# Cross-attention and a mixture of experts: five dense units first, the reload on one queue, the last unit added last

## What was changed

The units run as 5 dense, 4 sparse and 3 dense ones. The inversion stands behind step 9, no longer 10, and `row_of` behind step 11, no longer 12. SyncE alone reloads the scattered rows, in four transfers; POOL multiplies the first choices by their gates and ACT the second ones. VectorE adds both halves by 128x512 operations, and the last unit's output behind them, in 128x128 operations, with a store for each two tiles.

```diff
-FIRST_UNITS = [(e, h) for h in range(HALVES) for e in range(3)]
+FIRST_UNITS = [(0, 0), (1, 0), (2, 0), (0, 1), (1, 1)]
 SPARSE_EXPERTS = [3, 4, 5, 6]
-LAST_UNITS = [(7, h) for h in range(HALVES)]
+LAST_UNITS = [(2, 1), (7, 0), (7, 1)]
...
-        ... ROWS_AT, ROOT_AT, GATES_AT, KEPT_AT = 5, 6, 7, 8, 12, 13, 16, 17
-        TANH_AT, SQUARE_AT, PLACE_AT, INVERT_AT = 11, 15, 6, 10
+        ... ROWS_AT, ROOT_AT, GATES_AT, KEPT_AT = 5, 6, 7, 8, 11, 13, 16, 17
+        TANH_AT, SQUARE_AT, PLACE_AT, INVERT_AT = 11, 15, 6, 9
...
-        TURN_AT = {max(KEPT_AT - 1 + 2 * m, HCH * (m + 1)): m for m in range(UNITS - 1)}
+        TURN_AT = {max(KEPT_AT - 2 + 2 * m, HCH * (m + 1)): m for m in range(UNITS - 1)}
+        OUT_TILES = [(0, HT), (HT, HT + 2), (HT + 2, TILES)]
... sync
             for h in range(HALVES):
                 tt = slice(h * HT, (h + 1) * HT)
-                sp.dma_start(mixed[:, 0, tt, :], mixed_v[0, :, tt, :]).then_inc(mixed_loaded[h], 16)
-            for h in range(HALVES):
-                tt = slice(h * HT, (h + 1) * HT)
-                sp.wait_ge(out_half, h + 1)
-                sp.dma_start(out_v[:, tt, :], X1[:, tt, :]).then_inc(stored, 16)
+                for c in range(TOP_K):
+                    sp.dma_start(mixed[:, c, tt, :], mixed_v[c, :, tt, :]).then_inc(mixed_loaded[c][h], 16)
+            for n, (a, b) in enumerate(OUT_TILES):
+                sp.wait_ge(out_ready, n + 1)
+                sp.dma_start(out_v[:, a:b, :], X1[:, a:b, :]).then_inc(stored, 16)
... gpsimd, behind the last scatter
+            pool.wait_ge(gates_done, 1)
+            for h in range(HALVES):
+                pool.wait_ge(mixed_loaded[0][h], 16)
+                for t in range(h * HT, (h + 1) * HT):
+                    last = nc.gpsimd.tensor_scalar(mixed[:, 0, t, :], mixed[:, 0, t, :], gate_of[:, 0, t:t + 1], 1.0,
+                                                   ALU.mult, ALU.mult)
+                last.then_inc(mixed_pool_gated, 1)
... scalar, at the end
-            copy_out(UNITS - 1)
-            for i in range(SPARSE):
-                act.wait_ge(mixed_done[i], 16 * SLOT_CHUNKS)
-            for h in range(HALVES):
-                tt = slice(h * HT, (h + 1) * HT)
-                act.dma_start(mixed[:, 1, tt, :], mixed_v[1, :, tt, :]).then_inc(mixed_loaded[h], 16)
             act.wait_ge(gates_done, 1)
             for h in range(HALVES):
-                act.wait_ge(mixed_loaded[h], 16 * TOP_K)
+                act.wait_ge(mixed_loaded[1][h], 16)
                 for t in range(h * HT, (h + 1) * HT):
                     last = nc.scalar.activation(mixed[:, 1, t, :], mixed[:, 1, t, :], ACT.Copy,
                                                 scale=gate_of[:, 1, t:t + 1])
                 last.then_inc(mixed_gated, 1)
+            copy_out(UNITS - 1)
... vector
             def add_mixed(h):
-                dve.wait_ge(gates_done, 1)
-                dve.wait_ge(mixed_loaded[h], 16 * TOP_K)
-                dve.wait_ge(y_used, UNITS - HALVES + h + 1)
-                for t in range(h * HT, (h + 1) * HT):
-                    last = nc.vector.scalar_tensor_tensor(
-                        out=X1[:, t, :], in0=mixed[:, 0, t, :], scalar=gate_of[:, 0, t:t + 1],
-                        in1=X1[:, t, :], op0=ALU.mult, op1=ALU.add)
-                last.then_inc(mixed_first, 1)
+                tt = slice(h * HT, (h + 1) * HT)
+                dve.wait_ge(y_used, UNITS - 1)
+                dve.wait_ge(mixed_pool_gated, h + 1)
+                nc.vector.tensor_tensor(X1[:, tt, :], X1[:, tt, :], mixed[:, 0, tt, :], ALU.add)\
+                    .then_inc(mixed_first, 1)
                 dve.wait_ge(mixed_first, h + 1)
                 dve.wait_ge(mixed_gated, h + 1)
-                tt = slice(h * HT, (h + 1) * HT)
-                nc.vector.tensor_tensor(X1[:, tt, :], X1[:, tt, :], mixed[:, 1, tt, :], ALU.add).then_inc(out_half, 1)
+                nc.vector.tensor_tensor(X1[:, tt, :], X1[:, tt, :], mixed[:, 1, tt, :], ALU.add)\
+                    .then_inc((out_ready, mixed_added)[h], 1)
+
+            def combine_last():
+                m = UNITS - 1
+                dve.wait_ge(mixed_added, 1)
+                turned_y = y_turn_bank.rearrange("p (t e) -> p t e", e=EMB)
+                for j in range(HT):
+                    t = half_of(m) * HT + j
+                    at = t * EXPERTS + expert_of(m)
+                    dve.wait_ge(y_turned, m + 1)
+                    last = nc.vector.scalar_tensor_tensor(
+                        out=X1[:, t, :], in0=turned_y[:, j, :], scalar=gate[:, at:at + 1], in1=X1[:, t, :],
+                        op0=ALU.mult, op1=ALU.add)
+                    if j % 2 == 1:
+                        last.then_inc(out_ready, 1)
...
-            combine(UNITS - 1)
             for h in range(HALVES):
                 add_mixed(h)
+            combine_last()
```

More of the change, by code:

```diff
@@ L236, in xattn_moe @@
             "xe_turned xe_hi_done xe_done y_out y_turned y_used")
-        mixed_gated, mixed_first, out_half, stored = sems("mixed_gated mixed_first out_half stored")
+        mixed_gated, mixed_pool_gated, mixed_first, mixed_added, out_ready, stored = sems(
+            "mixed_gated mixed_pool_gated mixed_first mixed_added out_ready stored")
         mixed_done = sems(" ".join(f"mixed_done{i}" for i in range(SPARSE)))
-        mixed_loaded = sems("mixed_loaded0 mixed_loaded1")
+        mixed_loaded = [sems("mixed_loaded00 mixed_loaded01"), sems("mixed_loaded10 mixed_loaded11")]
         x_rows = nc.dram_tensor("x_rows", (ROWS + P, EMB), f32, kind="Internal").ap()
@@ L247, in xattn_moe @@
         w2_v = w2.rearrange("e (c p) d -> p e c d", p=P)
-        CHOICE_AT, SECOND_AT, SPOTS_AT, CHUNKS_AT, ROWS_AT, ROOT_AT, GATES_AT, KEPT_AT = 5, 6, 7, 8, 12, 13, 16, 17
-        TANH_AT, SQUARE_AT, PLACE_AT, INVERT_AT = 11, 15, 6, 10
+        CHOICE_AT, SECOND_AT, SPOTS_AT, CHUNKS_AT, ROWS_AT, ROOT_AT, GATES_AT, KEPT_AT = 5, 6, 7, 8, 11, 13, 16, 17
+        TANH_AT, SQUARE_AT, PLACE_AT, INVERT_AT = 11, 15, 6, 9
         WARM_UP = 7
@@ L376, in _ @@
                 tt = slice(h * HT, (h + 1) * HT)
-                sp.dma_start(mixed[:, 0, tt, :], mixed_v[0, :, tt, :]).then_inc(mixed_loaded[h], 16)
-            for h in range(HALVES):
-                tt = slice(h * HT, (h + 1) * HT)
-                sp.wait_ge(out_half, h + 1)
-                sp.dma_start(out_v[:, tt, :], X1[:, tt, :]).then_inc(stored, 16)
-            sp.wait_ge(stored, 16 * HALVES)
+                for c in range(TOP_K):
[3 more added lines that the diff above has]
+                sp.dma_start(out_v[:, a:b, :], X1[:, a:b, :]).then_inc(stored, 16)
+            sp.wait_ge(stored, 16 * len(OUT_TILES))
         @block.gpsimd
```

## The computation

```python
x = x + xattn(layernorm(x), ctx)
xt = layernorm(x).reshape(T, d)
gates = softmax(xt @ Wg)
idx1, idx2 = first and second choice of each token
w1, w2 = gate1 / (gate1 + gate2 + 1e-9), gate2 / (gate1 + gate2 + 1e-9)
pos1, pos2 = position of the token in its expert's list      # kept if < C = 512
xe[idx, pos] = xt                                            # rows of each expert
ye = gelu(xe @ W1 + b1) @ W2 + b2
x = x + ye[idx1, pos1] * (w1 * keep1) + ye[idx2, pos2] * (w2 * keep2)
```

## Where the time went without the edit

| what | value |
| --- | --- |
| median of 3 runs | 147.04 us |
| the profiled execution's own time | 147.27 us |
| its span | 145.5 us |
| busy: PE, DVE, ACT, POOL | 124.7, 107.5, 89.2, 92.8 us |
| PE busy between 80 and 132 us, granted clock | 52.0 of 52 us, 1.00 |
| PE busy between 137 and 145.5 us | 0.09 us |
| turns of the last three outputs start (chain, timeline) | 119.36, 125.39, 131.49 us |
| POOL, 128x128 with a factor for each partition: xn, xrow | 446 ns, 806 ns each |
| POOL, one indirect gather: mean, gap to the next | 1,010 to 1,052 ns, 0.30 us |

### Its profile

How to read it: one execution, slowest core, us unless ns; L and a number is a source line. 1 busy time by engine, 2 the same in 40 slices (tenths; PEclk the granted TensorE clock), 3 DMA queues, 4 the chain that set the end, 5 groups by cost and what they waited for, 6 DMA issues and landing times.

```text
span 145.5 us, 2957 instructions
## 1 busy us (share of the span) xinstructions
PE 124.7 (86%) x1053; PEld 96.5 (66%) x1053; DVE 107.5 (74%) x234; ACT 89.2 (61%) x167; POOL 92.8 (64%) x132
## 2 busy tenths in 40 slices
PE   6689688769999998999989999999999999997400
PEld 2247557648787777877758888888878778784200
DVE  1458986979999757729895499998976847668372
ACT  4236235423353478649976969787879787792160
POOL 8647999996797784270093778778977575573000
PEclk9969999999999999999999999999999999999955
DMA  3995001443233322112002133346101010000724
GB/s 91 264 349 176 0 7 74 147 144 113 61 103 90 97 81 68 36 36 77 0 0 72 36 54 43 61 47 48 6 0 36 19 37 18 8 9 0 219 70 144
DMA packets 15773, 10.69 MB, mean 73 GB/s; under 512 B 1440, under 2 KB 14368, under 8 KB 15760
## 3 DMA queue, kind: packets, MB, share of 16 engines
q1 hardware_dynamic: 13392, 8.14, 18.8%
q0 software_dynamic: 1024, 1.49, 6.7%
q10 hardware_dynamic: 1344, 0.89, 2.2%
HBM read 7.39 MB, written 3.74 MB: 76 GB/s over the span
## 4 chain that ended last, share of the span: by engine, by line
PE 48%; DVE 16%; POOL 16%; issue 4%; ACT 2%; DMA 2%; ACTq 0%; DVEq 0%
PE bank L1021 7%; PE score L1021 7%; PE bank L1023 7%; PE bank L1022 6%; PE score L1022 6%; PE score L1023 6%; POOL w_lo L470 4%; PE bank L1260 4%; DVE shifted L762 3%; DVE h_lo L804 2%; POOL xrow L485 2%; POOL w_hi L467 2%; DMA shifted<-mixed_rows 2%; DVE mx L751 2%; POOL Xb L445 2%
## 5 line engine op out<-in xcount | busy, mean ns | idle before, releaser
L804 DVE TENSOR_TENSOR h_lo<-score,h_hi 128x512 fp32r<-128x512 f32 x48 | 32.4, 687 | 9.7 <-ACT h_hi L621 9.0
L614 ACT ACTIVATE score<-score,pb 128x512 f32<-128x512 f32 x48 | 31.6, 661 | 9.8 <-PE score L1023 8.6
L600 ACT ACTIVATE probs<-bank 128x512 f32<-128x512 f32 x24 | 13.5, 596 | 22.9 <-PE bank L1092 22.9
L621 ACT ACTIVATE h_hi<-score 128x512 fp32r<-128x512 f32 x40 | 24.0, 599 | 1.3
L470 POOL TENSOR_TENSOR w_lo<-w_raw,w_hi 128x512 fp32r<-128x512 f32 x16 | 20.5, 1283 | 1.3
L541 POOL DMA_INDIRECT mixed_rows<-xn,row_of x16 | 15.9, 991 | 8.4 <-issue 4.4
L1021 PE MATMUL bank<-h_hi,w_lo 128*128 128x512 f32 x48 | 19.3, 403 | 1.8 <-DVE h_lo L804 1.8
L1023 PE MATMUL bank<-h_hi,w_hi 128*128 128x512 f32 x48 | 18.9, 394 | 0.0
L1022 PE MATMUL bank<-h_lo,w_hi 128*128 128x512 f32 x48 | 18.8, 391 | 0.0
L1092 PE MATMUL bank<-cst,shifted 128*128 128x128 f32 x96 | 13.5, 277 | 0.7 <-ACT probs L600 0.7
L1021 PE MATMUL score<-x_hi,w_lo 128*128 128x512 f32 x32 | 13.8, 430 | 0.0
(11 more groups left out here) (160 smaller groups left out, 261.2 us busy)
## 6 DMA issues: line engine op xcount, KB each, us to landing
w_raw<-in_w SPq DMA_DIRECT2D x16, 256.0 KB, 2.9
x_rows<-xrow SPq DMA_DIRECT2D x17, 64.0 KB, 1.6
mixed_rows<-y_sb SPq DMA_DIRECT2D x4, 256.0 KB, 5.3
X<-in_x SPq DMA_DIRECT2D x2, 256.0 KB, 4.3
shifted<-mixed_rows SPq DMA_DIRECT2D x2, 256.0 KB, 2.9
shifted<-mixed_rows ACTq DMA_DIRECT2D x2, 256.0 KB, 3.2
out<-X SPq DMA_DIRECT2D x2, 256.0 KB, 2.3
mixed_rows<-xn,row_of POOLq DMA_INDIRECT x16, 2.2
```

Source lines behind the costliest of these rows:

```text
L600: nc.scalar.activation(probs[:, t % 2, j * QUAD * P:(j + 1) * QUAD * P], turned_bank[u % 2][:], ACT.Exp, scale=SCALE).then_inc(exp_done, 1)
L614: nc.scalar.activation(score[:, r, :], score[:, r, :], ACT.Gelu, bias=B("b1")[:, at:at + 1]).then_inc(gelu_done, 1)
L621: nc.scalar.activation(h_hi[:, r, :], score[:, r, :], ACT.Copy).then_inc(h_hi_done, 1)
L804: nc.vector.tensor_tensor(h_lo[:, r, :], score[:, r, :], h_hi[:, r, :].bitcast(f32), ALU.subtract).then_inc(h_done, 1)
```

## On the chip

New time over old: 1.0078, so slower.

The kernel became slower. The changed kernel took 148.57 us in the median of 20 executions (147.18 to 149.49), the kernel before 146.98 us beside it (146.69 to 147.69); the ratio of the mean times is 1.0078 (1.0053 to 1.0104). Three executions of the changed kernel that lie more than 1.5% above its fastest are left out of this ratio; the medians have all 20. Even the fastest execution is above the predicted range. The executions of the changed kernel fall into two groups: 7 of 20 took 147.18 to 147.56 us at a mean granted clock of 0.989 to 0.991, and 13 took 148.30 to 149.49 us at 0.966 to 0.980. The profiled execution, 147.18 us with a span of 145.0 us, is of the first group.

The account below looks back on a forecast made before the run. The prediction took back-to-back TensorE and the serial tail behind it as the bounds. A tail gain of 4.2 us less 2.4 us of standstill gave about 1.8 us, so 145.3 us, between 144.1 and 146.7.

Parts of the forecast that it names:

- The gain of the tail: Behind TensorE's last product: scattered rows ready one unit earlier, work until about 138.6 instead of 142.75; 4.2 us off.
- The predicted path: Behind TensorE: last output's copy and turn, four adds of 0.69 us, 1.13 us of last unit's adds, then store.
- The POOL rate of 446 ns: Tail gating: POOL's eight multiplies, at the 446 ns of its xn rows, end before 136.
- the reload: Tail: scattered rows' reload starts near 127.5 instead of 133.60, four transfers issued 0.47 us apart, landing by about 132.
- The standstill for the first gathers: First sparse unit, four steps sooner, indices only one: TensorE waits 1.6 to 2.6 us for gathered rows, not regained.
- later experts gather in 5.3 us against 6.1 us a unit, so they don't add: Sparse units after the first: gathers take less time than a unit, so they add no standstill.
- the strongest way to a slower kernel: Longest stall lowers the clock and POOL multiplies at 806 ns: 148 us; any slower outcome had 0.12.
- POOL at 806 ns: Tail gating: POOL multiplies at xrow's 806 ns, holding the second half's adds; with a lowered clock, 148 us.

Follow-up runs that it names:

- new tail alone: The changed kernel with the order of units, inversion, index and turns put back as in the kernel before; 148.26 us beside 146.9, ratio 1.0091.

## Afterwards

### Why the prediction was wrong

It gave 145.3 us, between 144.1 and 146.7, as a gain of 4.2 us in the tail less 2.4 us of standstill at the first sparse unit. The kernel took 148.57 us beside 146.98. The main cause: TensorE lost 4.7 us from step 14 on instead of 2.4 (2.4 in the wait for the first gathers, 2.1 in three waits for VectorE, 0.2 not assigned), which used up the 4.8 us that the tail gained. The rest is the granted clock: 13 of 20 executions lie 0.7 us or more above the other seven, at a lower mean clock, so that the median is 1.0 to 1.4 us above those seven. In a profiled execution of the same kind, of the kernel with the low parts moved ahead, the clock fell to 1.2 GHz behind the wait at step 14 and cost 1.6 us. The prediction's sum had neither the waits for VectorE nor the clock.

**The gain of the tail (4.2 us) was right, and a little small.** From the end of TensorE's last product to the end of the span 9.84 us became 5.03, 4.8 us less. With TensorE earlier (the low part moved ahead and the first sparse unit fed with rows already there) it was 5.04 us again. The predicted path is the one that ended last: VectorE's four adds behind the last h_lo, then the last unit's. The POOL rate of 446 ns was too cautious (361 to 372 ns), and the reload lagged (POOL's second half was there 5.1 us after the first issue), but neither was on the path that ended last.

**The standstill for the first gathers (1.6 to 2.6 us) was right as a wait.** The trace shows 2.24 us, 2.4 us of lost time. But it was not a term by itself: with the gathers' wait taken away TensorE stood 2.40 us three steps further on, for the low part of the same rows, since VectorE was still at the gates of steps 16 and 17 and at a sum. Taken away alone the wait brought 0.2 to 0.7 us; together with the low parts moved ahead of the sums 4.0 to 4.3 us, to 144.31 us. The first sparse unit came four steps sooner into the steps in which VectorE finishes the routing, and that second reason to wait was not in the sum.

**The step that failed is "later experts gather in 5.3 us against 6.1 us a unit, so they don't add".** The later gathers indeed added nothing; the split of the gathered rows into a high part (ScalarE) and a low part (VectorE) did. The diff also moves the turns of the outputs by one step (`KEPT_AT - 2`), which puts VectorE's sums of dense units into steps 17, 19, 21, 23, 25. The low parts of the gathered rows are due in steps 17, 21, 25 and 29. In the kernel before the sums stood in even steps and the low parts in odd ones; now three of four low parts stand behind a sum of 1.13 us and the 0.64 to 0.95 us that VectorE idles for the sum's input. Each cost TensorE 0.7 us, 2.1 us in all. With the two swapped, and nothing else, the time fell by 1.7 to 2.1 us, to 146.55, and the three waits were gone. Putting the turns back by that one step, with the new order kept, was not run. The prediction says nothing of this line of the diff, nor of VectorE between the units. The Trainium skill says on its page TensorE: Matmul & The Clock Gate (Architectural detail: the array is 16× 32×32, not 1× 128×128) that ScalarE and VectorE take their instructions strictly first in, first out. The trace agrees: a low part whose input was ready at 94.25 started at 96.47, after the sum.

**The clock was put at nothing in the sum, and the strongest way to a slower kernel thought too unlikely.** The prediction gave 148 us for a wait at its longest (2.6 us) that lowers the clock, together with a slow POOL, and 0.12 for any slower outcome. The wait did not have to be at its longest. With the low parts moved ahead, the matmuls of 128x512 behind an idle stretch of 2.27 us went from 0.23 to 0.43 us apart and stayed there for 3.4 us, 1.6 us lost. With the index put back by a step the wait was 3.62 us, and all four executions lay together at 150.27 us. With TensorE kept busy by nine matmuls through the same wait the time was 147.45 us, 0.55 us above the kernel before instead of 1.59. None of the 13 longer executions of the changed kernel itself was profiled; that they are such executions is read from their times and their mean clock (0.966 to 0.980 against 0.989 to 0.991). A lower clock between 8 and 12 us lowers this mean too, but cost only 0.3 us. The other half of that way, POOL at 806 ns, did not come, so 148 us, though close to the 148.57 measured, is in part luck. The same page of the Trainium skill (What's actually happening) says that "the default state is throttled, and activity releases the throttle". The wait with idling and the wait with work agree with it.

**What the sum lacked besides.** Time less span grew from 1.8 to 2.2 us, 0.4 us that no row of a trace shows. They come with the new tail, also in the old order of units (2.14 to 2.19 us). Four more semaphores alone don't cause them (1.76 to 1.84 us); the cause stays open.

At the same clock the sum closes. The profiled execution of the changed kernel (147.18 us) had the full clock in the first 20 us and behind the wait. So had one of the kernel before with four unused semaphores (146.96 us). Against it the last product starts 4.63 us later, 4.83 us less lie behind that product, and 0.42 us more outside the span: 0.22 us in all. So without any loss of clock the change gains nothing; what the other executions lose above that goes with a lower mean clock.

### What to carry to other kernels

When a stage is moved ahead, list for every engine what now falls into the same step, not only the transfer that the stage waits for: here VectorE's sums met the low parts in three steps, and its gates met the first one. An engine that takes its work in order should have what the bound engine needs next ahead of what nobody waits for yet. A wait of 2.3 us on TensorE cost 1.6 us more behind it here; price both, or fill the wait.

### What the runs showed of the hardware

- The granted clock fell behind idle stretches of 2.27 and 2.40 us in the profiled executions of two runs, and stayed at 1.00 behind 2.24 us in that of the changed kernel. It stayed at 1.00 behind one of 1.16 us. Behind 2.27 us it fell about 1 us after TensorE had resumed; behind 3.62 us it was low at the first matmul. By their times, executions of the same program differ in this.
- The same happens near the start: behind 2.01 us of idling at 8 us the kernel before ran at 1.2 GHz (0.50 between 9 and 11 us), the changed kernel behind 1.91 us did not. It cost 0.3 us up to step 14, so two profiles have to be compared there before a difference of this size is given to a change.
- A wait by itself costs more than its idle row: three rows of 0.47 us stood for 2.1 us of lost time, since the trace counts idling from the modelled end of the matmul before (0.40 us long at a spacing of 0.23), and the first matmul after a wait takes 0.07 us more (0.47 us).
- Two of the three waits have the name "issue" and one that of POOL's weights, where the low part on VectorE had ended 0.1 us before; the swap on VectorE removed all three.
- Four transfers of 256 KB on one queue: an engine started on the third one's data 5.1 us after the first issue (changed kernel, POOL's second half) and on the fourth one's 5.8 us after it (new tail alone, ScalarE's second half).
